# A transformer tower on one core: the conv block's channel softmax fed through a scratch tensor in HBM

**Profiler page.** One profiled execution on the slowest core, in us unless ns is written; L12 is line 12 of the kernel. 1 busy time (PEld: TensorE's weight loads), 2 busy tenths in 40 slices (PEclk: granted clock), 3 DMA queues, 4 the chain that ended last, 5 costly groups with the idle time before them and its releaser, 6 DMA issues.

```text
span 1732.8 us, 28690 instructions
## 1 busy us (share of the span) xinstructions
PE 1714.7 (99%) x7922; PEld 786.9 (45%) x7922; DVE 1231.8 (71%) x2944; ACT 911.6 (53%) x1771; POOL 978.6 (56%) x869
## 2 busy tenths in 40 slices
PE   8989999999999999999999999999999999999999
PEld 4534444444444444444444444444444444444444
DVE  5777776777777677776777777777766777776655
ACT  4454565555455554564545555554564545555533
POOL 3355565565656565565565656565555565655444
PEclk9999999999999999999999999999999999999999
DMA  5244444444435444444444434444444445445334
GB/s 186 58 80 107 98 101 106 115 103 115 108 83 115 106 112 112 94 102 107 113 105 115 105 83 117 106 109 115 85 107 110 110 103 121 95 94 110 89 76 110
DMA packets 530900, 181.32 MB, mean 105 GB/s; under 512 B 489136, under 2 KB 505520, under 8 KB 530864
## 3 DMA queue, kind: packets, MB, share of 16 engines
q1 hardware_dynamic: 526768, 172.50, 43.0%
q0 software_dynamic: 4096, 8.40, 2.2%
HBM read 22.94 MB, written 41.68 MB: 37 GB/s over the span
## 4 chain that ended last, share of the span: by engine, by line
PE 88%; DVE 4%; ACT 3%; issue 2%; SPq 1%; DMA 1%; POOL 0%; ACTq 0%; DVEq 0%; POOLq 0%
PE mm L549 23%; PE mm L550 23%; PE mm L551 23%; PE mm L623 6%; PE mm L622 6%; PE fr L559 1%; PE fr L560 1%; PE fr L561 1%; PE mm L630 1%; PE mm L638 1%; PE fr L576 1%; DMA sel_t_lo<-sel_n_lo 1%; PE fr L585 1%; PE fr L578 1%; PE fr L577 1%
## 5 line engine op out<-in xcount | busy, mean ns | idle before, releaser
L465 POOL TENSOR_TENSOR n_lo<-w_sb,n_hi 128x512 f16<-128x512 f32 x128 | 148.2, 1158 | 232.7 <-ACT n_hi L905 232.5
L458 POOL TENSOR_TENSOR w_sb<-w_sb 128x512 f16<-128x512 f32 x128 | 151.7, 1186 | 198.2 <-ACT w_sb L927 198.2
L909 ACT ACTIVATE q_hi<-mm,q_bias 128x512 f16<-128x512 f32 x128 | 87.7, 687 | 244.0 <-PE mm L551 244.0
L549 PE MATMUL mm<-vo_hi,nt_hi 128*128 128x512 f16 x512 | 194.1, 379 | 1.6 <-DVE q_lo L1153 1.6
L549 PE MATMUL mm<-nt_hi,m_hi 128*128 128x512 f16 x512 | 194.9, 381 | 0.0
L550 PE MATMUL mm<-nt_lo,m_hi 128*128 128x512 f16 x512 | 194.9, 381 | 0.0
L551 PE MATMUL mm<-nt_hi,m_lo 128*128 128x512 f16 x512 | 194.6, 380 | 0.0
L920 ACT ACTIVATE w_sb<-mm,s_bias 128x512 f32<-128x512 f32 x128 | 88.0, 687 | 202.6 <-DVE s_bias L1172 202.6
L551 PE MATMUL mm<-v_hi,pt_lo 128*128 128x512 f16 x512 | 194.1, 379 | 0.0
L550 PE MATMUL mm<-v_lo,pt_hi 128*128 128x512 f16 x512 | 194.1, 379 | 0.0
L551 PE MATMUL mm<-nt_hi,q_lo 128*128 128x512 f16 x512 | 194.1, 379 | 0.0
(11 more groups left out here) (146 smaller groups left out, 3389.7 us busy)
## 6 DMA issues: line engine op xcount, KB each, us to landing
out_h<-res SPq DMA_DIRECT2D x64, 256.0 KB, 2.7
out_h<-w_sb SPq DMA_DIRECT2D x64, 256.0 KB, 2.6
x_turn<-x_blk SPq DMA_DIRECT2D x31, 256.0 KB, 2.2
x_t<-x_turn SPq DMA_DIRECT2D x124, 64.0 KB, 2.7
w_sb<-in_w_qkv SPq DMA_DIRECT2D x8, 256.0 KB, 4.5
gathered_sb<-in_emb,idx POOLq DMA_INDIRECT x128
pt_hi<-w_sb SPq DMA_TRANSPOSE x128, 2.4
pt_lo<-w_sb SPq DMA_TRANSPOSE x128, 2.4
```

The source lines that it names most:

```text
L458: nc.gpsimd.tensor_tensor(out=p_lo[:, j, :], in0=prob[:, j, :], in1=p_hi[:, j, :], op=ALU.subtract).then_inc(p_split, 1)
L465: nc.gpsimd.tensor_tensor(out=n2_lo[:, j, :], in0=n2[:, j, :], in1=n2_hi[:, j, :], op=ALU.subtract).then_inc(n2_split, 1)
L549: nc.tensor.matmul(dst[:, :], a_hi(c), b_hi(c), start=(c == 0), stop=False)
L909: nc.scalar.activation(q_hi[:, j, :], mm[QUERY_BANK[j]][:, :], ACT.Identity, bias=q_bias[:, j:j + 1]).then_inc(q_high, 1)
```

**Starting point.**

| what | value |
|---|---|
| time, median of 3 runs | 1734.48 us |
| the profiled execution | 1735.09 us, span 1732.8 us |
| mean granted TensorE clock | 0.997 of full speed |
| VectorE busy | 1231.8 us (71%) |
| ScalarE busy | 911.6 us (53%) |
| GpSimd busy | 978.6 us (56%) |
| DMA moved | 181.32 MB, mean 105 GB/s |
| chain that ended last | PE 88%, DVE 4%, ACT 3%, issue 2% |

**Computes.**

```python
x = emb_table[sequences] * sqrt(128) + positional_encoding      # (32, 512, 128)
x = transpose(x, (0, 2, 1))                                     # channels first: (32, 128, 512)
xc = conv1d(pad_left(x, 2), conv_w) + conv_b                    # (32, 128, 512)

def softpos_axis1(x, spos):
    sel = softmax(x, axis=1)                                    # over the 128 channels
    ext = einsum('bjt,jk->bkt', sel, spos)
    return concatenate([x, ext], axis=1)

h = concatenate([softpos_axis1(x, spos0), softpos_axis1(xc, spos1)], axis=1)   # (32, 512, 512)
h = h + attention(layernorm(h))
h = h + ternary_linear(layernorm(h))
```

**Change tried.** In the kernel after the change, TensorE transposes the conv block only for batches 0 and 1. For the 30 batches from 2 on, VectorE turns the 32x32 blocks of the conv block within each group of partitions (`turn_conv`), one DMA writes the result to a scratch tensor in HBM (`spill_conv`), and four DMAs read it back with the groups of partitions exchanged (`move_conv`). The maximum and the difference read the turned block from SBUF. Several queue orders change too: in the SyncE list, `turn_sel(g, 1)` goes ahead of `spill_x(e)`; on ScalarE and GpSimd the x block's halves go ahead of the conv block's; on VectorE `turn_conv` stands at the head of the step, and the conv block's shift and softmax stand one score tile later.

```diff
# SyncE
+            def spill_conv(g):
+                sp.wait_ge(conv_turned, g - 1)
+                settle()
+                sp.dma_start(conv_dram[:, :, :], conv_blk[:, :, :]).then_inc(conv_spilled, 16)
+
+            def move_conv(g):
+                sp.wait_ge(conv_spilled, 16 * g - 16)
+                settle()
+
+                sp.wait_ge(softpos_step[1], SOFTPOS_STEPS * g - 3)
+                settle()
+                for m in range(NT):
+                    sp.dma_start(conv_t[m * BLK:(m + 1) * BLK, :, :],
+                                 conv_dram[:, m, :].rearrange("(i p) t -> p i t", i=NT)).then_inc(conv_moved, 16)
...
             def step(b, p, S=True, G=True, TW=True, FR=True):
                 g, e = b + 2, b + 3
+                if TW and not early(g, 2):
+                    move_conv(g)
                 if S:
                     for j in range(NT):
                         turn_p(b, j)
+                if TW:
+                    turn_sel(g, 1)
                 if FR:
                     spill_x(e)
-                if TW:
-                    turn_sel(g, 1)
...
                     turn_n2(b, 1)
                     turn_n2(b, 2)
+                if FR:
+                    spill_conv(e)
+                if S:
                     turn_n2(b, 3)
# GpSimd
-                if TW:
-                    sel_rest(g, 1)
+                if FR:
+                    sel_rest(e, 0)
                 if S:
                     p_rest(b, 3)
-                if FR:
-                    sel_rest(e, 0)
+                if TW:
+                    sel_rest(g, 1)
# TensorE, in every step and in the first one written out by hand
                 if TW:
                     extension(g, 0)
-                    conv_transpose(g, p)
...
             extension(2, 0)
-            conv_transpose(2, 0)
# ScalarE
                 if TW:
                     store_ext(g, p, 0)
-                    channel_exp(g, 1)
                 score_exp(b, 2)
                 prob_half(b, 2)
-                if TW:
-                    sel_half(g, 1)
+                if FR:
+                    sel_half(e, 0)
+                if TW:
+                    channel_exp(g, 1)
                 score_exp(b, 3)
                 prob_half(b, 3)
-                if FR:
-                    sel_half(e, 0)
+                if TW:
+                    sel_half(g, 1)
# VectorE
+            def turn_conv(g, p):
+                if not early(g, 3):
+                    dve.wait_ge(conv_spilled, 16 * g - 32)
+                nc.vector.transpose(conv_blk[:, :, :].rearrange("p m (c b) -> p c m b", c=NT).bitcast(U32),
+                                    h[p][:, CONV_BLK, :].rearrange("p (c m a) -> p c m a", c=NT, m=NT).bitcast(U32)
+                                    ).then_inc(conv_turned, 1)
...
-                else:
+                elif early(i, 2):
                     dve.wait_ge(conv_t_ready, i + 1)
                     src = fr[1][:, :].rearrange("p (c k) -> p c k", c=NT)
-                nc.vector.reduce_max(ch_max[:, w, :], src, AX_X).then_inc(softpos_step[w], 1)
+                else:
+                    dve.wait_ge(conv_moved, 64 * i - 64)
+
+                    src = conv_t[:, :, :].rearrange("p i (c b) -> p c i b", c=NT)
+                nc.vector.tensor_reduce(ch_max[:, w, :], src, AX_XY if len(src.shape) == 4 else AX_X, ALU.max
+                                        ).then_inc(softpos_step[w], 1)
...
                 f, g, e, o = b + 1, b + 2, b + 3, 1 - p
+                if TW:
+                    dve.wait_ge(h_conv_ready, g + 1)
+                    turn_conv(g, p)
                 if FR:
                     embed(e)
-                if TW:
-                    dve.wait_ge(h_conv_ready, g + 1)
-                    ln1_stats(p, X_BLK)
-                    ln1_stats(p, CONV_BLK)
                 score_shift(b, 0)
                 if FR:
                     channel_shift(e, 0)
                     turn_x(e)
                 score_shift(b, 1)
                 if TW:
+                    ln1_stats(p, X_BLK)
+                    ln1_stats(p, CONV_BLK)
+                if FR:
+                    channel_softmax(e, 0)
+                score_shift(b, 2)
+                if TW:
                     channel_shift(g, 1)
+                score_shift(b, 3)
+                if TW:
+                    channel_softmax(g, 1)
                     dve.wait_ge(h_ext_ready, 2 * g + 1)
                     ln1_stats(p, XEXT_BLK)
-                score_shift(b, 2)
-                if TW:
-                    channel_softmax(g, 1)
-                score_shift(b, 3)
-                if FR:
-                    channel_softmax(e, 0)
```

More of the change, by code:

```diff
@@ L12 @@
 AX_X = mybir.AxisListType.X
+AX_XY = mybir.AxisListType.XY
 P = 128
@@ L96, in lm_tower @@
         x_t = sb("x_t", [P, NT, P])
+        conv_blk = sb("conv_blk", [P, NT, P])
+        conv_t = sb("conv_t", [P, NT, P])
         ch_max = sb("ch_max", [P, 2, NT])
@@ L150, in lm_tower @@
         x_dram = nc.dram_tensor("x_turn", [P, NT, P], F32, kind="Internal").ap()
+        conv_dram = nc.dram_tensor("conv_turn", [P, NT, P], F32, kind="Internal").ap()
         ids_loaded = sem("ids_loaded")
@@ L197, in lm_tower @@
         conv_t_ready = sem("conv_t_ready")
+        conv_turned = sem("conv_turned")
+        conv_spilled = sem("conv_spilled")
+        conv_moved = sem("conv_moved")
         ext_ready = sem("ext_ready")
@@ L499, in step @@
                     p_rest(b, 2)
+                if FR:
+                    sel_rest(e, 0)
+                if S:
+                    p_rest(b, 3)
                 if TW:
                     sel_rest(g, 1)
-                if S:
-                    p_rest(b, 3)
-                if FR:
-                    sel_rest(e, 0)
                 if more:
@@ L1002, in step @@
                     store_ext(g, p, 0)
-                    channel_exp(g, 1)
                 score_exp(b, 2)
                 prob_half(b, 2)
+                if FR:
+                    sel_half(e, 0)
+                if TW:
+                    channel_exp(g, 1)
+                score_exp(b, 3)
+                prob_half(b, 3)
                 if TW:
                     sel_half(g, 1)
-                score_exp(b, 3)
-                prob_half(b, 3)
-                if FR:
-                    sel_half(e, 0)
                 if QV:
@@ L1095, in channel_shift @@
                     dve.wait_ge(sel_split[w], i - w)
-                nc.vector.tensor_tensor(out=chan[w][:, :, :], in0=src,
-                                        in1=ch_max[:, w, :].unsqueeze(2).to_broadcast([P, NT, P]),
-                                        op=ALU.subtract).then_inc(softpos_step[w], 1)
+                if len(src.shape) == 4:
+                    nc.vector.tensor_tensor(out=chan[w][:, :, :].rearrange("p c (i b) -> p c i b", i=NT), in0=src,
+                                            in1=ch_max[:, w, :].unsqueeze(2).unsqueeze(3
+                                                                                       ).to_broadcast([P, NT, NT, BLK]),
+                                            op=ALU.subtract).then_inc(softpos_step[w], 1)
+                else:
+                    nc.vector.tensor_tensor(out=chan[w][:, :, :], in0=src,
+                                            in1=ch_max[:, w, :].unsqueeze(2).to_broadcast([P, NT, P]),
+                                            op=ALU.subtract).then_inc(softpos_step[w], 1)
             def channel_softmax(i, w):
```

**Estimate beforehand.** The prediction took TensorE, busy for 99% of the span, to bound the kernel. From 1734.5 us it took 13.2 us for the transposes and 0.3 us for the first wait, giving 1721.0 us, between 1717.5 and 1727.0 us.

**Outcome.** The kernel now needs 0.75% less time.

| | before | after |
|---|---|---|
| median of the runs | 1734.89 us (4 runs) | 1720.64 us (4 runs) |
| lowest to highest | 1733.85 to 1736.85 us | 1720.04 to 1723.71 us |
| ratio after / before | | 0.9925, 95% interval 0.9913 to 0.9937 |
| profiled execution, span | 1732.8 us | 1718.2 us |

A forecast was written before the change was run, and what follows sets the result against it.

The forecast's parts named there:

- TensorE bounds the kernel, and a removed instruction gives back its slot: TensorE, busy 99% of the span: removing four transposes per step gives back 0.44 us, if nothing new makes it wait.
- 30 steps, 13.2 us: TensorE's transposes of the conv block: 0.44 us given back in each of 30 steps, 13.2 us in all.
- The first wait gets some tenths shorter: First step: the conv block's low half goes ahead of the x spill, which may shorten TensorE's 6.4 us wait by some tenths.
- 6 us from issue to use, of which the DMA transpose needs about 2.4: Extension product, the chain's deadline: low half issued at 886.89, needed at 892.96; the DMA transpose takes about 2.4 us.
- The order of the other queues moves little: Queues other than TensorE's: their new order was to matter little, perhaps some tenths off the first step's wait; 0.3 us counted.
- The added work is off the path: VectorE's block transpose and slower reads, about 1 us per step at 71% busy, and the HBM way lie elsewhere than TensorE.
- The strongest way to the other side: Late read-back delays conv halves about 1 us every step, adding 30 us and lowering the clock: about 1752 us; slower, 0.06.

**Why the prediction came out right, and where its steps missed.**

**The main cause.** The change takes four transposes out of TensorE's list in each of 30 steps, on an engine that is busy for 99% of the span, and its new queue orders keep that from coming back as a wait. A step went from 52.03 to 51.59 us. With only the transposes put back into the changed kernel it took 1732.72 us instead of 1720.64; with the new orders alone, on the old turn, 1732.05 us. The two parts, 12.1 us for the slots and 3.4 us for the orders (against the 1735.44 us of the kernel before in those runs), together 15.5 us, are a little more than the 14.8 us between that kernel before and 1720.64 us. The forecast had the slots nearly right (13.2 us), but gave almost no part to the orders that keep their gain. That these orders were in the change, and that smaller misses offset each other, was luck as far as the forecast goes.

**TensorE bounds the kernel, and a removed instruction gives back its slot: right.** The forecast read the slot as 0.44 us between the starts of neighbours, not as the 0.60 us that the four transposes last. Put back, the slot is 0.44 us again. The Trainium skill, "TensorE: Matmul & The Clock Gate", "Wait — 56ns, not 53.3ns?", has 215.7 ns between the starts of two 512-column matmuls at 2.4 GHz; this trace has 0.216 us.

**30 steps, 13.2 us: over by one.** The forecast multiplied 0.44 us by all 30 steps. The first step's transposes lie ahead of a wait for the conv block's low half, which takes up whatever is saved before it. So 29 sets count, 29 x 0.437 = 12.7 us.

**The first wait gets some tenths shorter: wrong.** The first step's wait for the low half was to shrink because its transpose is now issued ahead of the x block's spill. It went from 6.4 to 7.3 us. The low half was issued earlier, at 105.66 instead of 105.91 us, but used 3.7 instead of 2.6 us after its issue.

**The short waits: missed.** Five extension products in the steady steps came 2.9 us late in all, and the forecast counted nothing for them, though it quoted the row that sums four waits to 8.4 us with a longest of 6.4. The new orders took them away. The sum of the two profiled spans is: 12.7 + 2.9, less 0.9 up to the end of the first wait, less 0.5 for one new wait in the last steps, gives 14.2 of 14.6 us; 0.4 us is not accounted for. That the forecast of 1721.0 us met 1720.64 us rests on these terms offsetting each other: it had 13.5 us as 13.2 + 0.3.

**"6 us from issue to use, of which the DMA transpose needs about 2.4": wrong on both sides.** The 6 us came from one step of one timeline, a good one. In every second step of the kernel before there were 3.6 us at the median from the issue of the low half to its use. And 2.4 us is what other turns of its kind take from issue to landing: this one landed after 3.2 us at the median, and after 3.3 to 3.7 us where the product was late. The real slack of the short steps was about a tenth of a microsecond, and taking 0.44 us out of the step ahead of the product makes it negative. With the transposes left out and the old orders kept, the kernel took 1728.23 us instead of 1734.51: half of the slots' 12.7 us was gone into waits. In one longer run of that kernel, 1731.81 us, 13 products were late by 12.4 us together.

**"The order of the other queues moves little": wrong, and by the most.** Only putting the spill of the x block back ahead of the conv block's turn, 0.7 us of queue time, made the changed kernel take 1732.77 us, 12.1 us more. With it the low half also landed 3.2 us after its issue at the median instead of 2.6 us. In the changed kernel the tightest steady step has 3.60 us from issue to use and does not wait, since the low half landed after 2.55 us. What is to spare there is about a microsecond, and only 0.2 us lay between landing and use in one step near the end.

**The added work is off the path: right.** The block turn on VectorE and the way through HBM were to cost no time. With the turn left out altogether the kernel took 1720.67 us, the same. VectorE's busy time grew by 11.7 us over the span, 0.4 us per step, where the forecast gave about 1 us. The maximum read from SBUF takes 677 ns where it took 680 from PSUM, and the difference 711 where it took 692, so the slower reads that the forecast counted are hardly there. The 0.4 us is a balance: the block turn adds 708 ns per step, and the scaling of the softmaxes, two per step, went from 833 to 1059 ns each, while two kinds of small layer-norm instructions got shorter by 27 us over the span. The read-backs landed in 1.9 us, and VectorE waited for them once, 1.3 us.

**The strongest way to the other side: right in kind, wrong in size.** It was to be late conv halves, a microsecond in every step, a lower clock after each, and 1752 us. With the spill put back ahead of the turn that way opened: 11 late products, about 1 us each, and 1732.77 us. The clock did not fall after them: behind a wait of 1.05 us the next matmuls start 0.22 us apart. In the steady steps it did not fall at all; it fell during the wait of 7 us in the first step.

**What to carry to other kernels.**

On an engine that is full, price a removed instruction by the distance between the starts of its neighbours, and then ask which product now falls due earlier, and read its slack over all steps, not over one: here one step showed 6.1 us and the one before it 3.7, of which 3.5 were needed. Take the landing time of that very transfer, not the median of its kind: 3.2 us against 2.4. A short transfer that nobody waits for can cost far more than its own time when it is issued ahead of one that is due: 0.7 us of queue time, and the later landing that came with it, made the kernel 12 us longer. Where two parts of a change lean on each other, try each alone as well as the pair: the slots were worth 6.3 us on the old orders and 12.1 us on the new, the orders 3.4 us on the old turn.

**What the runs showed of the hardware.**

**A full TensorE can be relieved by a longer way round.** VectorE's block turn, a write to HBM and four reads replace four transposes, at no measured cost. The Trainium skill, "VectorE: DVE Perf Modes", "Rules for kernel authors", advises TensorE for a 128x128 transpose where a PSUM destination will do. On this kernel the measurement decides otherwise: 1720.64 us with the way round, 1732.05 us with TensorE and the same orders. The Trainium skill, "VectorE: DVE Perf Modes", "The three transpose paths", says that VectorE turns only 32x32 blocks, which is why this kernel needs the scratch tensor to put the blocks in place; no run here tried another width.

**How soon a transpose landed went with the order of the transfers around it.** In the steady steps of the four kernels with the new order, where the spill of the x block is the next transfer behind it, the conv block's low half landed 2.5 to 2.6 us after the start of its issue (medians of 28 steps each). In the four kernels with the old order, where the spill is ahead of it and two 256 KB stores follow at once, it landed after 3.2 to 3.5 us. In the first step it was the other way round: there it was used 3.5 to 3.7 us after its issue with the new order, and 2.6 to 2.7 us after it with the old one, where four 64 KB reads follow. So a large transfer right behind a transpose is not enough to tell when it lands. No run varied one neighbour by itself, and some landing events are missing from the traces.

**The clock.** In the kernel after, a low clock was seen in two places of the start-up (and in the last microseconds of the span): from 48 to 52 us, behind some 6 us of transposes and products one column wide, and from the second half of the first step's long wait on. The stretches of the kernel after (start and end, length, then busy us of PE, PEld, DVE, ACT and POOL with counts, granted clock, DMA share, GB/s), and TensorE's timeline behind the wait:

```profile
48.00:50.00 2.00, 2.00 (x8) 1.42 (x7) 2.00 (x6) 0.60 (x1) 0.00 (x0) 0.59 0.00 0
50.00:52.00 2.00, 2.00 (x4) 0.84 (x3) 1.97 (x4) 0.63 (x1) 0.00 (x0) 0.56 0.00 0
...
104.00:108.00 4.00, 0.00 (x0) 0.00 (x0) 3.93 (x9) 0.25 (x1) 2.88 (x4) 0.80 0.57 112
108.00:112.00 4.00, 2.62 (x7) 0.97 (x8) 1.05 (x2) 0.60 (x1) 3.37 (x5) 0.50 0.49 151
112.00:116.00 4.00, 4.00 (x17) 1.66 (x16) 3.18 (x10) 1.19 (x3) 3.51 (x3) 0.85 0.46 98
```

```profile
109.38 0.61 PE L603 MATMUL fr<-sel_t_hi,spos_hi 128*128 128x512 f16 x1 [7.35 <-DMA sel_t_lo<-sel_n_lo]
109.78 0.63 PE L604 MATMUL fr<-sel_t_lo,spos_hi 128*128 128x512 f16 x1
110.21 0.63 PE L605 MATMUL fr<-sel_t_hi,spos_lo 128*128 128x512 f16 x1
```

The granted clock is 0.50 from 108 to 112 us, the 1.2 GHz level, and matmuls start 0.43 us apart until 113.2 us, about ten of them at double price, 2 us. Behind the idle times of up to 1.6 us in the steady steps the matmuls kept their 0.22 us in all eight kernels, so a wait there cost its own length and no more.
